# A cross-attention and FFN kernel: the first attention computed by pairs of tiles

**Profiler page.** The page is one execution under the profiler, slowest core; times in us unless marked ns, Lnnn a source line. Parts: engine busy times, 40 slices in busy tenths (PEclk is TensorE's granted clock), DMA queues, the critical chain, the costliest instruction groups (busy, mean ns, idle before and its releaser), DMA issues.

```text
span 85.0 us, 1685 instructions; the slowest of 8 cores (83.4 to 85.0 us)
## 1 busy us (share of the span) xinstructions
PE 77.6 (91%) x582; PEld 52.1 (61%) x582; DVE 54.9 (65%) x148; ACT 39.6 (47%) x97; POOL 29.7 (35%) x62
## 2 busy tenths in 40 slices
PE   4994599999999999999999999998999799998970
PEld 1372468964666885375566575476655387995730
DVE  1035098999997551788877799783536975827640
ACT  1522035378668944256727854865133255442110
POOL 5960408352557997999100006000000600000220
PEclk9999999999999999999999999999999999999999
DMA  0889999598960210001000000000000000000011
GB/s 0 228 227 253 325 310 268 113 86 223 362 219 26 79 21 10 9 5 9 8 0 0 0 0 0 8 0 0 8 0 0 0 0 0 0 8 0 0 62 62
DMA packets 4503, 6.22 MB, mean 73 GB/s; under 512 B 1842, under 2 KB 2831, under 8 KB 4367
## 3 DMA queue, kind: packets, MB, share of 16 engines
q1 hardware_dynamic: 4207, 6.03, 26.3%
q10 hardware_dynamic: 288, 0.09, 0.4%
HBM read 5.58 MB, written 0.26 MB: 69 GB/s over the span
## 4 chain that ended last, share of the span: by engine, by line
PE 72%; DVE 10%; DMA 9%; issue 3%; ACT 1%; SPq 1%; DVEq 0%
PE PS L948 10%; DMA xT<-in_xT 9%; PE PS L961 8%; PE PS L988 5%; PE PS L1070 5%; PE PS L799 5%; PE PS L1012 5%; PE PS L912 4%; PE PS L854 4%; PE PS L1042 3%; PE PS L791 3%; PE PS L1103 2%; PE PS L835 2%; PE PS L1090 2%; PE PS L1056 2%
## 5 line engine op out<-in xcount | busy, mean ns | idle before, releaser
L363 POOL TENSOR_TENSOR rstd<-ve,half_neg 128x2 f32<-128x2 f32 (+1 forms) x12 | 8.0, 664 | 44.8 <-DVE ve L633 36.9
L730 ACT ACTIVATE probs<-PS,neg_max 128x1024 f32<-128x1024 f32 (+1 forms) x8 | 8.9, 1114 | 9.4 <-DVE neg_max L549 9.4
L549 DVE TENSOR_REDUCE neg_max<-PS 128x1 f32<-128x1024 f32 (+1 forms) x8 | 9.8, 1222 | 5.2 <-PE PS L948 5.2
L791 PE MATMUL PS<-warm 128*128 128x512 bf16 x27 | 9.0, 461 | 1.2 <-DVE warm L472 1.2
L948 PE MATMUL PS<-kT,qT 32*128 32x512 f32 (+1 forms) x40 | 8.9, 626 | 0.0
L961 PE MATMUL PS<-ident,probs 128*128 128x128 f32 (+1 forms) x64 | 8.2, 270 | 0.2 <-ACT probsT L739 0.2
L961 PEld LDWEIGHTS PS<-ident,probs 128*128 128x128 f32 (+1 forms) x64 | 6.8, 140 | 1.3 <-ACT probs L730 0.6
L988 PEld LDWEIGHTS PS<-probsT,values 128*32 128x32 f32 x160 | 3.2, 109 | 4.5 <-issue 3.5
L563 DVE COPY probsT<-PS 128x512 f32<-128x512 f32 (+1 forms) x8 | 5.2, 656 | 0.7 <-PE PS L961 0.2
L791 PEld LDWEIGHTS PS<-warm 128*128 128x128 bf16 x27 | 3.1, 118 | 4.1 <-issue 1.9
L835 PE MATMUL PS<-score_w,xT 128*128 128x77 f32 x32 | 4.2, 273 | 1.4 <-DMA xT<-in_xT 1.4
(11 more groups left out here) (132 smaller groups left out, 155.7 us busy)
## 6 DMA issues: line engine op xcount, KB each, us to landing
x_sb<-in_x SPq DMA_DIRECT2D x4, 256.0 KB, 7.4
xT<-in_xT SPq DMA_DIRECT2D x4, 256.0 KB, 7.7
w_o<-in_w_o SPq DMA_DIRECT2D x1, 1024.0 KB, 14.8
w_qkv<-in_w_qkv SPq DMA_DIRECT2D x1, 832.0 KB, 9.5
w_out<-in_w_out SPq DMA_DIRECT2D x1, 512.0 KB, 15.4
w<-in_w SPq DMA_DIRECT2D x1, 256.0 KB, 3.9
rows<-in_rows SPq DMA_DIRECT2D x1, 256.0 KB, 14.7
out<-res SPq DMA_DIRECT2D x2, 128.0 KB, 1.8
```

Of the source, the lines that this page charges most:

```text
L363: return pool.tensor_tensor(dst, src, half_neg[:, 0:n], ALU.pow)
L549: dve.tensor_reduce(neg_max[0:m, t:t + 1], PS[0:m, s_banks(t), :].rearrange("p b k -> p (b k)"), X_AXIS, ALU.max, negate=True).then_inc(s_ ...
L730: act.activation(probs[0:m, t % 3, :], PS[0:m, s_banks(t), :].rearrange("p b k -> p (b k)"), ACT.Exp, bias=neg_max[0:m, t:t + 1], accum_ou ...
L791: pe.matmul(PS[:, bank, :], warm[:, 0:P], warm[:, :], start=True, stop=True)
```

**Timings so far.**

- time before: 86.84 us, median of 2 runs (86.76 to 86.92)
- the profiled execution's own time: 87.21 us
- its span on the slowest core: 85.0 us (cores 83.4 to 85.0)
- TensorE (PE) busy: 77.6 us, 91%
- TensorE weight loads (PEld): 52.1 us, 61%
- VectorE (DVE) busy: 54.9 us, 65%
- ScalarE (ACT) busy: 39.6 us, 47%
- GpSimd (POOL) busy: 29.7 us, 35%
- granted TensorE clock: 1.0 in all 40 slices of the span

**Reference program.**

```python
def _L0_ffn_ref(x, ...):
    for e in range(4):
        xn = _layernorm(x[:, e * n:(e + 1) * n, :], norm_w, norm_b)
        m = d // 2 ** e
        xm = xn[..., :m]
        # q, k, v of this quarter: xm @ w[:, :m].T + b
    attn = softmax(einsum('bhqd,bhkd->bhqk', q, k) * d ** -0.5, axis=-1)
    attn_out = einsum('bhqk,bhkd->bhqd', attn, v)   # back to (b, t, d)
    for e in range(4):
        m = d // 2 ** e
        out = einsum('bnm,om->bno', attn_out[:, quarter e, :m], o_w[:m, :m]) + o_b[:m]   # padded to d
        # + x[:, quarter e, :]

x = x + xattn0(layernorm(x), ctx)      # before it
x = x + ffn0(layernorm(x))             # this part
x = x + xattn1(ctx, ctx, layernorm(x)) # 16 heads, 77 keys
x = x + ffn1(layernorm(x))
```

**Modification.** The 8 tiles are worked in 4 pairs. The scores of both tiles of a pair are issued together, behind the exponentials of both tiles of the pair before; the heads are placed anew so that the two tiles use different row groups. The values product gives two column groups to each tile, so that one bank holds both tiles' results (two partial sums each). Reciprocals, their transpose, and the scaling are done once for a pair. The output product contracts 128 partitions that hold two tiles, and the 256-column product has five matmuls in place of eight; some of them contract 64 partitions only. The orders of work of the engines are written anew. The matrix w_o that is loaded has 4 slices of 256 columns in place of 8.

```diff
-PERM = [[0, 1, 4, 3], [2, 5, 6, 7]]
+PERM = [[0, 2, 1, 3], [6, 4, 5, 7]]
 TURNS = 2
 WQK = (HR + 1) * DH0
-Q_COLS = [SEGS * OWN, P]
+Q_COLS = [SEGS * OWN, OWN]
...
 TILES = [[(0, P, 0, P)], [(1, P, 0, OWN), (5, 0, OWN, OWN)], [(0, 0, 0, P)], [(1, 0, 0, P)], [(2, 0, 0, P)],
          [(3, 0, 0, P)], [(4, 0, 0, OWN), (6, 0, OWN, OWN)], [(7, 0, 0, OWN)]]
 NT = len(TILES)
+PAIR = 2
+NP = NT // PAIR
+PG = HR // PAIR
 ROWS_OF = [sum(n for _, _, _, n in parts) for parts in TILES]
 
-OUT_PARTS = {1: [(0, 0, 0, P), (1, 0, 1, OWN)],
-             0: [(2, 0, 0, P), (3, 0, 1, P), (4, 0, 2, P), (5, 0, 3, P), (1, OWN, 5, OWN), (6, 0, 4, OWN), (6, OWN, 6, OWN),
-                 (7, 0, 7, OWN)]}
+OUT_SETS = [(0, 1), (2, 3), (4, 7), (6, 5)]
+
+OUT_PARTS = {1: [(0, 0, HR, 0, OWN, 0, 0), (0, 0, PG, OWN, OWN, 0, OWN)],
+             0: [(1, 0, HR, 0, P, 0, 0), (0, PG, HR, OWN, OWN, 3, 0), (2, 0, HR, 0, P, 1, 0), (3, 0, HR, 0, OWN, 2, 0),
+                 (3, 0, PG, OWN, OWN, 3, 0)]}
...
-SEAM_PE = {3: [("op", 0)], 4: [("zT", 0)], 6: [("op", 1, 0)]}
-OUT_GROUPS = [(0, 1), (1, 8)]
-TAIL_PE = [("e", 0, 0), ("rr", NT - 1), ("pv", NT - 1), ("op", 1, 1), ("tt", 0, 0), ("e", 0, 1), ("zT", 1), ("e", 1, 0), ("tp", 0, 0),
+OUT_GROUPS = [(0, 1), (1, 2), (2, 3), (3, 5)]
+TILES_PE = [("s", 0), ("vp", 1, 1), ("vp", 2, 0), ("vp", 2, 1), ("t", 0, 0), ("t", 0, 1), ("s", 1), ("t", 1, 0), ("vp", 3, 0),
+            ("t", 1, 1), ("vp", 3, 1), ("t", 2, 0), ("t", 2, 1), ("s", 2), ("t", 3, 0), ("r", 0), ("t", 3, 1), ("pv", 0), ("op", 0),
+            ("t", 4, 0), ("s", 3), ("t", 4, 1), ("r", 1), ("pv", 1), ("t", 5, 0), ("zT", 0), ("t", 5, 1), ("t", 6, 0), ("op", 1, 0),
+            ("t", 6, 1), ("op", 1, 1), ("r", 2), ("pv", 2), ("t", 7, 0), ("r", 3), ("t", 7, 1), ("e", 0, 0), ("op", 1, 2), ("pv", 3),
+            ("op", 1, 3)]
+TAIL_PE = [("tt", 0, 0), ("e", 0, 1), ("zT", 1), ("e", 1, 0), ("tp", 0, 0),
            ("tt", 0, 1), ("e", 1, 1), ("wf", 0), ("tt", 1, 0), ("tp", 0, 1), ("tt", 1, 1), ("tp", 1, 0), ("aT", 0), ("tp", 1, 1),
            ("wo", 0), ("aT", 1), ("uT", 0), ("wo", 1), ("ff", 0), ("fill", 1), ("uT", 1), ("fill", 2), ("ff", 1)]
-SEAM_DVE = {3: [("op", 0)]}
-TAIL_DVE = [("at", NT - 2), ("e", 0, 0), ("at", NT - 1), ("op", 1), ("e", 0, 1), ("e", 1, 0), ("e", 1, 1), ("tt", 1, 0), ("n1", 0),
+TILES_DVE = [("m", 0), ("m", 1), ("vo", 1), ("vo", 2), ("t", 0), ("rec", 0), ("m", 2), ("m", 3), ("t", 1), ("vo", 3), ("t", 2), ("m", 4),
+             ("m", 5), ("rec", 1), ("at", 0), ("t", 3), ("op", 0), ("n2", 0), ("rec", 2), ("m", 6), ("t", 4), ("at", 1), ("m", 7),
+             ("t", 5), ("t", 6), ("rec", 3), ("at", 2), ("t", 7)]
+TAIL_DVE = [("e", 0, 0), ("at", 3), ("op", 1), ("n2", 1), ("e", 0, 1), ("e", 1, 0), ("e", 1, 1), ("tt", 1, 0), ("n1", 0),
             ("wf", 0), ("n1", 1), ("wo", 0), ("wo", 1), ("ff", 0), ("ff", 1)]
-SEAM_ACT = {4: [("zT", 0)]}
-TAIL_ACT = [("rr", NT - 1), ("e", 0, 0), ("tt", 0, 0), ("zT", 1), ("e", 0, 1), ("tt", 0, 1), ("e", 1, 0), ("e", 1, 1), ("tt", 1, 1),
+TILES_ACT = [("x", 0), ("x", 1), ("t", 0), ("t", 1), ("x", 2), ("x", 3), ("t", 2), ("t", 3), ("r", 0), ("x", 4), ("x", 5), ("t", 4), ("r", 1),
+             ("x", 6), ("t", 5), ("x", 7), ("zT", 0), ("t", 6), ("r", 2), ("t", 7), ("r", 3)]
+TAIL_ACT = [("e", 0, 0), ("tt", 0, 0), ("zT", 1), ("e", 0, 1), ("tt", 0, 1), ("e", 1, 0), ("e", 1, 1), ("tt", 1, 1),
             ("aT", 0), ("aT", 1), ("uT", 0), ("uT", 1)]
...
-        w_o = sb("w_o", [P, H0, D])
+        w_o = sb("w_o", [P, len(OUT_SETS), D])
...
-        rec0 = sb("rec0", [P, NT])
+        rec0 = sb("rec0", [P, NP, P])
         probs = sb("probs", [P, 3, S])
-        probsT = sb("probsT", [P, 2, T, P])
-        rec_rows = sb("rec_rows", [P, NT, P])
-        attn0 = sb("attn0", [P, NT, P])
+        probsT = sb("probsT", [P, 2 * PAIR, T, P])
+        rec_rows = sb("rec_rows", [P, NP, P])
+        attn0 = sb("attn0", [P, NP, P])
...
-            def tile_rec(t):
-                m = ROWS_OF[t]
-                dve.wait_ge(p_ready, t + 1)
-                dve.reciprocal(rec0[0:m, t:t + 1], row_sum[0:m, t:t + 1]).then_inc(rec_ready, 1)
+            def pair_rec(p):
+                tiles = slice(PAIR * p, PAIR * (p + 1))
+                dve.wait_ge(p_ready, PAIR * (p + 1))
+                dve.reciprocal(rec0[:, p].rearrange("q (s r) -> q s r", s=PAIR),
+                               row_sum[:, tiles].unsqueeze(2).to_broadcast([P, PAIR, P // PAIR])).then_inc(rec_ready, 1)
 
             def tile_turned(t):
                 m = ROWS_OF[t]
                 dve.wait_ge(pt_ps, 2 * t + 2)
-                if t >= 2:
-
-                    dve.wait_ge(pv_done, t - 1)
-                dve.tensor_copy(probsT[:, t % 2, T // 2:T, 0:m], PS[:, 5, :].rearrange("p (k q) -> p k q", q=P)[:, :, 0:m]
+                if t >= 2 * PAIR:
+
+                    dve.wait_ge(pv_done, t // PAIR - 1)
+                dve.tensor_copy(probsT[:, t % (2 * PAIR), T // 2:T, 0:m], PS[:, 5, :].rearrange("p (k q) -> p k q", q=P)[:, :, 0:m]
                                 ).then_inc(pt_second, 1)
 
-            def tile_out(t):
-                m = ROWS_OF[t]
-                dve.wait_ge(pv_done, t + 1)
-                dve.wait_ge(rr_sb, t + 1)
-                dve.tensor_tensor(attn0[:, t, 0:m], PS[:, PV_BANK, 0:m], rec_rows[:, t, 0:m], ALU.mult).then_inc(at0_ready, 1)
+            def pair_out(p):
+                first, second = ROWS_OF[PAIR * p], ROWS_OF[PAIR * p + 1]
+                dve.wait_ge(pv_done, p + 1)
+                dve.wait_ge(rr_sb, p + 1)
+                last = dve.tensor_tensor(attn0[:, p, 0:second], PS[:, PV_BANK, 0:second], rec_rows[:, p, 0:second], ALU.mult)
+                if second < first:
+                    ps = slice(0, PG * DH0)
+                    last = dve.tensor_tensor(attn0[ps, p, second:first], PS[ps, PV_BANK, second:first],
+                                             rec_rows[ps, p, second:first], ALU.mult)
+                last.then_inc(at0_ready, 1)
...
-            def tile_scores(t):
-                if t == 0:
+            def pair_scores(p):
+                if p == 0:
 
                     pe.wait_ge(k0_sb, ITEMS)
                     pe.wait_ge(k1_first, 1)
                     pe.wait_ge(k1_sb, ITEMS - 1)
                     pe.wait_ge(q_turned, 32)
-                if t >= 2:
-                    pe.wait_ge(p_ready, t - 1)
-                for turn in range(TURNS):
-                    for h, q0, p0, n in TILES[t]:
-                        j, r = head_at(h)
-                        rows = slice((r + turn) % HR * DH0, ((r + turn) % HR + 1) * DH0)
-                        mm = pe.matmul(PS[p0:p0 + n, s_banks(t), :][:, turn], qT[rows, turn, Q_AT[j] + q0:Q_AT[j] + q0 + n],
-                                       kT[rows, j, turn * S // TURNS:(turn + 1) * S // TURNS], start=True, stop=True)
-                mm.then_inc(s_ps, 1)
-
-            def tile_turned(t):
+                else:
+                    pe.wait_ge(p_ready, PAIR * p)
+                for t in range(PAIR * p, PAIR * (p + 1)):
+                    for turn in range(TURNS):
+                        for h, q0, p0, n in TILES[t]:
+                            j, r = head_at(h)
+                            rows = slice((r + turn) % HR * DH0, ((r + turn) % HR + 1) * DH0)
+                            mm = pe.matmul(PS[p0:p0 + n, s_banks(t), :][:, turn], qT[rows, turn, Q_AT[j] + q0:Q_AT[j] + q0 + n],
+                                           kT[rows, j, turn * S // TURNS:(turn + 1) * S // TURNS], start=True, stop=True)
+                    mm.then_inc(s_ps, 1)
+
+            def tile_turned(t, half):
                 m = ROWS_OF[t]
                 pe.wait_ge(p_ready, t + 1)
-                if t == 0:
+                if t:
+                    pe.wait_ge((pt_first, pt_second)[half], t)
+                else:
                     pe.wait_ge(nT_sb, ITEMS)
-                for k in range(T):
-                    half, at = divmod(k, T // 2)
-                    if t and at == 0:
-                        pe.wait_ge((pt_first, pt_second)[half], t)
+                for at in range(T // 2):
+                    k = half * T // 2 + at
                     mm = pe.transpose(PS[:, 4 + half, at * P:at * P + m], probs[0:m, t % 3, k * P:(k + 1) * P], ident[0:m, 0:m])
-                    if at == T // 2 - 1:
-                        mm.then_inc(pt_ps, 1)
-
-            def tile_rows(t):
-                m = ROWS_OF[t]
-                pe.wait_ge(rec_ready, t + 1)
-                if t:
-                    pe.wait_ge(rr_sb, t)
+                mm.then_inc(pt_ps, 1)
+
+            def pair_rows(p):
+                pe.wait_ge(rec_ready, p + 1)
+                if p:
+                    pe.wait_ge(rr_sb, p)
                 else:
                     pe.wait_ge(v_ready, ITEMS)
-                if t >= min(SEAM_PE):
+                if p == 1:
                     pe.wait_ge(x2_ready, 2)
-                if t >= max(SEAM_ACT):
+                if p >= 2:
```

(120 more changed lines are left out.)

1 line of the change is left out of this document (removed).

**Outcome.** Change in run time: -1.0%.

The changed kernel takes 85.88 us (median of 27 runs) against 87.79 us (26 runs of the kernel before, measured beside it). The ratio is 0.9899 with a 95% interval of 0.9868 to 0.9929: 1.0% faster. That is 0.9 us, where the prediction had 2.8 us.

The account below looks back on a forecast made before the run. TensorE was taken to bound the kernel up to 64.4 us. It loses 6.4 us of work, 3.5 us return as waits, and the remaining 2.9 us reach the end: likeliest 84.0 us, range 82.4 to 86.0.

Parts of the forecast that it names:

- TensorE bounds the stage before the change: Up to 64.4 us TensorE has almost no idle time, busy 11.92 of 12.00 and 11.09 of 11.30 us.
- Matmuls on different row groups run side by side: Scores: matmuls on disjoint quarters of the array overlap, 1.3 us a pair against 2.1, 3.2 us less for four pairs.
- The output product saves 2.0 us: Output product: five matmuls for eight take 2.4 us, or 1.9 with the 64-partition ones side by side, against 3.9.
- Turning the reciprocals to rows once a pair saves 0.8 us, the values product 0.4 us: TensorE: four transposes of up to 0.25 us each go, 0.8 us; fewer beginnings in the values, about 0.4 us.
- Nothing else gets longer: Rest of the stage: the forecast gave no term for added work on any engine, so its size is nil.
- 3.5 us come back as waits: TensorE idles about 1 us before the first turn, some 0.5 us in each later round; VectorE late; 3.5 us put back.
- A pair's round takes 5.0 us: Scores to next scores: 1.3 us of scores, then 3.7 us for two maxima, an exponential and hand-overs; TensorE's work about 4.8.
- The way named to the other side: VectorE's maxima, copies and products line up, 1.2 us more in each of three rounds: 87.6 us; no chance of its own.

**Why the prediction was wrong: right direction, a third of the size.**

The kernel became 1.0% faster (ratio 0.9899, interval 0.9868 to 0.9929), about 0.9 us, where 2.8 us had been forecast. Below, the stage is the stretch from the first scores to the last sum of the output product; it went from 31.24 to 30.08 us, and a pair is two tiles of the attention worked together. **The main cause that the gain is so small is VectorE's reciprocal, which the change widened from one column a tile to 128 columns a pair.** Eight of 0.15 us became four of 0.94 us, and two of these stood in the chain of waits, in front of the maxima and of the first output. With the reciprocal taken over two columns, and its spreading left to TensorE (0.7 us more for it), the kernel took 83.75 us, 0.9722 of the kernel before (0.9667 to 0.9778), against 0.9899 with the wide one. The gain that there is comes from TensorE's work, 4.5 us less in the stage, of which 3.4 us turned into idle time.

Step by step:

- **TensorE bounds the stage before the change: right.** It was busy for 30.94 of 31.24 us there.
- **Matmuls on different row groups run side by side, so a pair's scores take 1.3 us in place of 2.1, 3.2 us less in all: right in three pairs, wrong in the first.** Three pairs took 1.1 us each, the first 2.15 us; that the sum was met all the same (3.4 us) is luck, as the three saved more than they were given. Its two tiles have matmuls of two shapes (32x128, then 32x64), and the second tile's weight loads started only when the first tile's matmuls were through. With all of the first pair's matmuls made 32x64, it took 1.11 us, and the stage 0.53 us less. The Trainium skill, page "TensorEngine Tiling (Array Packing)", section "Tiling Modes", has the rule: changing the tiling mode, not just the tile, drains TensorE. This trace agrees: 2.15 us with two modes, 1.11 us with one.
- **The output product saves 2.0 us: mis-sized.** It saved 1.1 us of busy time (4.8 to 3.7 us). Counted as the forecast did, up to the next instruction, the wide matmuls took 4.1 us before and 2.8 us after, where 1.9 us was forecast. They were priced as one block with the two that contract 64 partitions side by side. In fact these two wait for different pairs and stand 6 us apart in the order, and the last two of the five, four records, took 1.22 us.
- **Turning the reciprocals to rows once a pair saves 0.8 us, the values product 0.4 us: about right** (1.0 and 0.7 us of busy time).
- **Nothing else gets longer (no term was given for it): wrong.** On VectorE the reciprocals went from 1.2 to 3.8 us, to which the forecast gave nothing. On TensorE the 64 records of the probabilities' transposes went from 8.2 to 9.4 us of busy time (7.2 to 8.0 us up to the next instruction). Most tiles' eight are now issued in two halves with other work between; that this is the cause is only in part shown, as a kernel with the halves back together in six tiles of eight had 8.6 us of busy time, but still 7.8 us up to the next instruction. Scores, output product, rows, values and transposes fell by 5.0 us together, TensorE's busy time in the stage by 4.5 us, against 6.4 us forecast.
- **3.5 us come back as waits: the sum was met (3.4 us) by luck, as its terms were wrong.** The forecast laid them to the round that a pair's scores must wait for, two maxima and an exponential of the pair before, and to VectorE being late with the first output and the last maxima. TensorE never stood before a pair's scores (0.0 us of idle time there), nor before the first transposes, where 1 us had been put. It stood 1.00 us before the third tile's transposes, 1.35 us before the first output, 0.84 us in two waits before transposes of the sixth and seventh tiles, and 0.47 us before the last output. VectorE was late with the first output, as forecast, but with its reciprocal in front, which had become six times as long and had no term. With the narrow reciprocal TensorE idled 1.75 us: half of the 3.5 us forecast. The wide reciprocal thus stands for up to 1.9 us of idle time, of which TensorE's added work in that kernel covers 0.7 us, and for 1.2 us of the stage.
- **A pair's round takes 5.0 us: near in length, but not for the reason given.** From scores to scores the changed kernel took 5.2, 5.2 and 5.8 us, the last with the first output in it, and with the narrow reciprocal 5.2, 4.8 and 5.3 us. The first of these rounds was filled by TensorE's own work without a wait, its first scores being 2.15 us long, and a wide reciprocal stood in each of the other two.
- **The way named to the other side, VectorE's work lining up for 1.2 us more in each of three rounds: right in kind.** It was the reciprocals that lined up with the maxima, copies and products, and they cost the stage 1.2 us in all and not 3.6.

The sum can be checked against the runs. The forecast was a stage shorter by 2.9 us. On core 0 it became 1.16 us shorter; with the narrow reciprocal 2.37 us; with even shapes in the first pair as well 2.78 us (0.1 us less each against the other cores of the kernel before), and that kernel took 83.09 us, 0.9624 of the kernel before (0.9578 to 0.9671). So the reciprocal and the mixed shapes are nearly the whole distance between forecast and outcome. The smaller saving in the output product and the dearer transposes stand against the waits that were priced too high.

I also held, once the result was known, that the side-by-side scores were what the measured gain came from. That was wrong. With the heads back in their old places, so that the pairs' scores took 2.0 instead of 1.1 us in three pairs, the stage was 30.37 us against 30.08 us, so 0.3 us of the gain are theirs. Only with the narrow reciprocal do the places matter: 31.16 us with the old ones against 28.87 us with the new ones, 2.3 us. So in the kernel as changed, what the scores save is hidden: TensorE is busy for 2.3 us less than with the old places, and 2.0 us of these it waits. The same page of the Trainium skill, "TensorEngine Tiling (Array Packing)", section "Performance Considerations", warns that tiling speeds up TensorE but not the emptying of the banks, which may become the bottleneck. In this trace the engines beside TensorE did become the limit, but the copies ended only 0.8 of the 3.66 us of TensorE's idle time; what tipped the balance were the reciprocals, which read the sums of the exponentials and empty no bank.

What stays open: the price of the pair's gate (the scores of a pair wait for both exponentials of the pair before) by itself, and whether the wide reciprocals would have been hidden at other places in VectorE's order. A kernel with scores a tile at a time was slower (its stage 32.09 us against 28.87 us with the narrow reciprocal and scores by pairs), mostly by 2.8 us more of TensorE's work, but its orders were rewritten too.

**What to carry to other kernels.**

When a change takes work from the engine that bounds a stage, price every instruction of the other engines again by its new shape, also those that seem only to be merged: four reciprocals for eight were three times the work (3.8 us for 1.2 us), because each wrote 128 columns. A saving on one engine and a cost on another are not added: the placing of heads that lets two tiles' scores run side by side was worth 0.3 us with the wide reciprocal and 2.3 us with the narrow one, so test them crosswise. And matmuls that are to run side by side on parts of the array should have one shape: the pair of tiles with two shapes ran one behind the other, 2.15 us in place of 1.11.

**What the runs showed of the hardware.**

- VectorE's reciprocal costs by the columns that it writes, and more a column than the maximum. The groups of it in the kernel after:

```profile
L570 DVE RECIPROCAL rec<-row_sum 128x128 f32<-128x128 f32 x4 | 3.8, 944 | 0.0
L523 DVE RECIPROCAL sc_rec<-sc_sum 128x2 f32<-128x2 f32 x4 | 0.6, 156 | 0.0
L630 DVE RECIPROCAL rec<-PS 128x16 f32<-128x16 f32 x2 | 0.5, 258 | 1.9 <-PE PS L1082 1.9
```

  From 2 to 128 columns that is (944 - 156) / 126 = 6.3 ns a column, where the maximum over 1024 columns takes 1.22 us, 1.2 ns a column with its fixed part in it. The one of 16 columns, 0.26 us, reads a bank and fits near that line. The Trainium skill, page "VectorE: DVE Perf Modes", section "First, the fixed hardware budget", says that the reciprocal is an iterated division with a repeat count of 8. No run here shows the repetition; the reciprocal's price a column is about five times the maximum's.
- Two matmuls of 512 columns (four records) on two row groups, and eight records or sixteen on four row groups, take the same time up to the next instruction: 1.06 us for four records before, 1.07 us for eight and 1.05 us for sixteen, as long as they are of one shape and their parts of the array differ. With one row group shared by the two tiles a pair took 1.9 to 2.0 us.
- Broken up, the same transposes tend to cost more. Eight of 128x128 in a row took 0.87 to 1.04 us up to the next instruction in the kernel before; four between other matmuls took 0.44 to 0.59 us in the kernel after, that is 0.9 to 1.2 us for eight. All 64 took 7.2 us before and 8.0 us after. How much of this is the breaking up and how much the kind of matmul that stands beside them, no run here separates.
